# An expert-choice layer of eight experts as one unrolled pipeline

## The diff under test

The loop becomes one stage with all eight experts unrolled. The spreading of the scores and the counting move into that stage: experts 0 and 1 are counted at its start, and expert e + 2 while expert e is worked on. A second one-hot, `scaled`, carries the score in place of the one; its transposes return the rows, so that the sums of all experts can collect in one PSUM tile, `psY`, and X is added to once at the end. The weights have three buffers in place of two. The copies of `rank`, `score` and the biases at the head of each turn are gone.

```diff
@@ -2132,6 +2132,8 @@
 def expert_choice(nc, K, X, arrays, specs, own, ahead):
+    RING = 3
     with pool(nc, "l2f") as p:
         xn = p.sb("xn", [P, NT, C])
         xnT = p.sb("xnT", [P, KC, NTOK])
@@ -2139,152 +2141,192 @@
             own = ChoosingExperts(nc, p, arrays, specs)
             load(nc, own.loads)
         w, sources = own.w, own.sources
-        W1, W2 = ([first, p.sb(f"W{i + 1}_1", first.shape)] for i, first in enumerate(own.first))
+        W1, W2 = ([first, *[p.sb(f"W{i + 1}_{n}", first.shape) for n in range(1, RING)]] for i, first in enumerate(own.first))
         score = p.sb("score", [P, E, NT])
-        rank = p.sb("rank", [P, E * NT])
         over = p.sb("over", [P, E, NT])
         same = p.sb("same", [P, E, NT])
-        scores = p.sb("scores", [P, E, NTOK])
-        junk = p.sb("junk", [P, 2, NTOK])
...
+        rank = p.sb("rank", [P, E, NT])
+        scores = p.sb("scores", [P, 2, NTOK])
+        junk = p.sb("junk", [P, 2 * NT, NTOK])
         place = p.sb("place", [P, NT, P])
-        placeT = p.sb("placeT", [P, NT, P])
+        scaled = p.sb("scaled", [P, NT, P])
+        placeT = p.sb("placeT", [P, 2, NT, P])
         exT = p.sb("exT", [P, KC, P])
         hT = p.sb("hT", [P, FC, P])
         rows = p.sb("rows", [P, C])
-        flat_score = score[:].rearrange("p e t -> p (e t)")
-        with turns(nc, E // 2) as pair:
-            e = pair * 2
...
+        zero = p.sb("zero", [1, 512])
+        normalize(nc, K, X, xn, xnT, 1e-5)
+        gemms(nc, K, project_rows(w["gate"], E, xnT, lambda t: (lambda ps, step: nc.scalar.activation(score[:, :, t], ps, ACT.Sigmoid)), "s"))
+        with pool(nc, "l2e") as p2:
+            psB = p2.ps("psB", [P, NTOK])
+            psX = p2.ps("psX", [P, 2 * KC, P])
+            psP = p2.ps("psP", [P, NT, P])
+            psH = p2.ps("psH", [P, 2, 4, P])
+            psR = p2.ps("psR", [P, 512])
+            psY = p2.ps("psY", [P, NT, C])
+            with stage(nc, "spread", "spread_copied", "counted", "ranked", "placed", "scaled_ready", "gathered", "gathered_copied", "turned", "turned_copied",
+                       "inner_ready", "gelu_ready", "rows_ready", "rows_copied", "returned", "added", "cleared", *[f"loaded{i}" for i in range(RING)]) as \
+                    (block, spread, spread_copied, counted, ranked, placed, scaled_ready, gathered, gathered_copied, turned, turned_copied,
+                     inner_ready, gelu_ready, rows_ready, rows_copied, returned, added, cleared, *loaded):
+                @block.sync
+                def _(sp):
+                    for e in range(1, E):
+                        if e >= RING:
+                            sp.wait_ge(rows_ready, e - RING + 1)
+                        for dst, src in zip((W1[e % RING][:], W2[e % RING][:]), sources(e)):
+                            sp.dma_start(dst, src).then_inc(loaded[e % RING], 16)
+                    for i in range(RING):
+                        sp.wait_ge(loaded[i], 32 * len(range(i or RING, E, RING)))
+                @block.tensor
+                def _(pe):
+                    def spread_scores(e):
+                        if e:
+                            pe.wait_ge(spread_copied, e)
+                        for t in range(NT):
+                            last = nc.tensor.transpose(psB[:, t * P:(t + 1) * P], score[:, e, t:t + 1].to_broadcast([P, P]), K["ident"])
+                        last.then_inc(spread, 1)
+                    def gather(e):
+                        pe.wait_ge(placed, e + 1)
+                        for k in range(KC):
+                            for t in range(NT):
+                                last = nc.tensor.matmul(psX[:, k, :], xn[:, t, k * P:(k + 1) * P], place[:, t, :], start=t == 0, stop=t == NT - 1)
+                        last.then_inc(gathered, 1)
+                        pe.wait_ge(scaled_ready, e + 1)
+                        if e:
+                            pe.wait_ge(turned_copied, e)
+                        for t in range(NT):
+                            last = nc.tensor.transpose(psP[:, t, :], scaled[:, t, :], K["ident"])
+                        last.then_inc(turned, 1)
+                    def inner(e):
+                        pe.wait_ge(gathered_copied, e + 1)
+                        if e:
+                            pe.wait_ge(loaded[e % RING], 32 * len(range(e % RING or RING, e + 1, RING)))
+                        for f in range(FC):
                             for k in range(KC):
-                                for t in range(NT):
-                                    last = nc.tensor.matmul(psX[:, k, :], xn[:, t, k * P:(k + 1) * P], place[:, t, :], start=t == 0, stop=t == NT - 1)
-                            last.then_inc(gathered, 1)
...
+                                last = nc.tensor.matmul(psH[:, f // 4, f % 4, :], W1[e % RING][:, k, f * P:(f + 1) * P], exT[:, k, :], start=k == 0, stop=k == KC - 1)
+                            if f % 4 == 3:
+                                last.then_inc(inner_ready, 1)
+                    def outer(e):
+                        pe.wait_ge(gelu_ready, FC * (e + 1))
+                        for f in range(FC):
+                            nc.tensor.matmul(psR[:, 0:C], hT[:, f, :], W2[e % RING][:, f, :], start=f == 0, stop=False)
+                        nc.tensor.matmul(psR[:, 0:C], K["ones"][0:1, :], w["b2"][0:1, e * C:(e + 1) * C], start=False, stop=True).then_inc(rows_ready, 1)
+                    def give_back(e):
+                        pe.wait_ge(rows_copied, e + 1)
+                        pe.wait_ge(turned_copied, e + 1)
+                        for t in range(NT):
+                            last = nc.tensor.matmul(psY[:, t, :], placeT[:, e % 2, t, :], rows[:], start=False, stop=False)
+                        last.then_inc(returned, 1)
+                    def add_zero(first):
+                        for t in range(0, NT, 2):
+                            last = nc.tensor.matmul(psY[:, t:t + 2, :].rearrange("p t c -> p (t c)"), zero[:, 0:P], zero[:], start=first, stop=not first)
+                        return last
+                    spread_scores(0)
+                    spread_scores(1)
+                    pe.wait_ge(cleared, 1)
+                    add_zero(True)
+                    gather(0)
+                    for e in range(E):
+                        inner(e)
+                        if e:
+                            give_back(e - 1)
+                        if e + 2 < E:
+                            spread_scores(e + 2)
+                        if e + 1 < E:
+                            gather(e + 1)
+                        outer(e)
+                    give_back(E - 1)
+                    add_zero(False).then_inc(returned, 1)
+                @block.gpsimd
+                def _(gp):
+                    nc.gpsimd.memset(zero[:], 0.0).then_inc(cleared, 1)
+                @block.scalar
+                def _(act):
+                    def copy_scores(e):
+                        act.wait_ge(spread, e + 1)
+                        if e >= 2:
+                            act.wait_ge(ranked, e - 1)
+                        nc.scalar.copy(scores[:, e % 2, :], psB[:]).then_inc(spread_copied, 1)
+                    def copy_turned(e):
+                        act.wait_ge(turned, e + 1)
+                        if e >= 2:
+                            act.wait_ge(returned, e - 1)
+                        nc.scalar.copy(placeT[:, e % 2, :, :], psP[:]).then_inc(turned_copied, 1)
+                    copy_scores(0)
+                    copy_scores(1)
+                    copy_turned(0)
+                    for e in range(E):
+                        for f in range(FC):
+                            act.wait_ge(inner_ready, 2 * e + f // 4 + 1)
+                            nc.scalar.activation(hT[:, f, :], psH[:, f // 4, f % 4, :], ACT.Gelu, bias=w["b1"][:, e * FC + f:e * FC + f + 1]).then_inc(gelu_ready, 1)
+                        if e + 2 < E:
+                            copy_scores(e + 2)
+                        if e + 1 < E:
+                            copy_turned(e + 1)
+                @block.vector
+                def _(dve):
+                    def count(e):
+                        dve.wait_ge(spread_copied, e + 1)
+                        if e:
+                            dve.wait_ge(counted, 2 * NT * e)
+                        for t in range(NT):
+                            nc.vector.tensor_scalar(junk[:, 2 * t, :], scores[:, e % 2, :], score[:, e, t:t + 1], 0.0, ALU.is_gt, ALU.add,
+                                                    accum_out=over[:, e, t:t + 1]).then_inc(counted, 1)
+                            nc.vector.scalar_tensor_tensor(out=junk[:, 2 * t + 1, :], in0=scores[:, e % 2, :], scalar=score[:, e, t:t + 1], in1=w["before"][:, t, :],
+                                                           op0=ALU.is_equal, op1=ALU.mult, accum_out=same[:, e, t:t + 1]).then_inc(counted, 1)
```

(68 more changed lines are left out.)

## What the kernel has to compute

```python
def _L2_ffn_ref(x, Wg, W1, b1, W2, b2):
    B, L, H, E, FF, C = (4, 512, 256, 8, 1024, 2)
    b, l, h = x.shape
    e = Wg.shape[1]
    n = b * l
    k = min(max(int(n * C / e), 1), n)
    xt = x.reshape(n, h)
    S = jax.nn.sigmoid(xt @ Wg).T
    G, I = jax.lax.top_k(S, k)
    ex = xt[I]
    hid = jax.nn.gelu(jnp.einsum('ekh,ehf->ekf', ex, W1) + b1[:, None, :], approximate=False)
    out = (jnp.einsum('ekf,efh->ekh', hid, W2) + b2[:, None, :]) * G[..., None]
    new_x = jnp.zeros_like(xt).at[I.reshape(-1)].add(out.reshape(-1, h))
    return new_x.reshape(b, l, h)
```

## Baseline

| what | value |
|---|---|
| median of three runs | 3189.82 us (3188.66 to 3192.22) |
| the profiled execution's own time | 3189.07 us |
| its span in the trace | 3187.0 us |
| mean granted TensorE clock over the span | 0.869 |
| busy over the span: TensorE (PE) | 2593.7 us, 81% |
| busy over the span: VectorE (DVE) | 1587.6 us, 50% |
| busy over the span: ScalarE (ACT) | 1091.4 us, 34% |

### One profiled run, no edit

The page is one execution under the profiler, slowest core; times in us unless marked ns, Lnnn a source line. Parts: engine busy times, 40 slices in busy tenths (PEclk is TensorE's granted clock), DMA queues, the critical chain, the costliest instruction groups (busy, mean ns, idle before and its releaser), DMA issues. The chain is left out here.

```text
span 3187.0 us, 39222 instructions
## 1 busy us (share of the span) xinstructions
PE 2593.7 (81%) x14860; PEld 1455.0 (46%) x14864; DVE 1587.6 (50%) x2500; ACT 1091.4 (34%) x1994; POOL 273.4 (9%) x576
## 2 busy tenths in 40 slices
PE   2999998779999795999996597685873849888778
PEld 1344444355555463444443354251222635646347
DVE  3777875221111153888882875235986223232423
ACT  2566666121111031577772253122221213211210
POOL 0452000000000000000000451000000000000000
PEclk7899999879999998899998567886775979988889
DMA  7885541211222179565530000201000342010200
GB/s 205 192 208 116 95 83 19 81 40 40 79 79 79 73 252 247 118 122 111 100 46 26 10 1 0 75 1 54 1 0 27 132 171 106 31 53 1 87 0 7
DMA packets 122183, 252.50 MB, mean 79 GB/s; under 512 B 12182, under 2 KB 93782, under 8 KB 109654
## 3 DMA queue, kind: packets, MB, share of 16 engines
q1 hardware_dynamic: 117836, 233.10, 28.0%
q10 hardware_dynamic: 4176, 17.11, 1.4%
HBM read 205.24 MB, written 44.92 MB: 78 GB/s over the span
## 5 line engine op out<-in xcount | busy, mean ns | idle before, releaser
L659 DVE TENSOR_REDUCE sta_parts<-sta_psA 128x1 f32<-128x1024 f32 x544 | 625.6, 1187 | 194.2 <-PE sta_psA L575 192.5
L717 ACT ACTIVATE sta_probs<-sta_psS 128x512 f32<-128x512 f32 x1056 | 576.0, 597 | 274.8 <-PE sta_psS L586 272.8
L586 PE MATMUL sta_psS<-L_xattn_qS,L_xattn_kst 99*128 99x256 bf16 x2112 | 356.1, 278 | 11.3 <-ACT sta_probs L717 6.6
L575 PE MATMUL sta_psA<-L_xattn_kst,L_xattn_qS 99*128 99x512 bf16 x1088 | 293.3, 387 | 54.0 <-PEq L59 39.3
L586 PEld LDWEIGHTS sta_psS<-L_xattn_qS,L_xattn_kst 99*128 99x128 bf16 x2112 | 161.4, 98 | 259.0 <-ACT sta_probs L717 183.3
L596 PE MATMUL sta_psO<-sta_probs,L_xattna_V 128*32 128x256 f32 x2560 | 190.8, 386 | 0.0
L575 PEld LDWEIGHTS sta_psA<-L_xattn_kst,L_xattn_qS 99*128 99x128 bf16 x1088 | 104.2, 99 | 138.6 <-DVE sta_parts L659 45.9
L1524 DVE TENSOR_TENSOR l0f_hT<-exp_psG,l0f_gel 128x512 f32<-128x512 f32 x72 | 49.8, 691 | 204.5 <-PE exp_psG L1493 204.5
L199 ACT ACT_TABLE_LOAD x14 | 18.0, 1283 | 362.3 <-PEq L59 362.3
L1509 ACT ACTIVATE l0f_gel<-exp_psA 128x512 f32<-128x512 f32 x72 | 43.0, 597 | 275.2 <-PE exp_psA L1490 275.2
L2086 PE MATMUL l2t_psY<-l2t_hc,top_consts_weights 128*128 128x512 f32 x128 | 94.8, 861 | 28.5 <-DVE l2t_hc L2122 28.5
(11 more groups left out here) (581 smaller groups left out, 4258.7 us busy)
## 6 DMA issues: line engine op xcount, KB each, us to landing
L_xattn_kst<-L_xattn_keys SPq DMA_DIRECT2D x192, 136.0 KB
L_xattn_kst<-L_xattn_keys SPq DMA_DIRECT2D x192, 128.0 KB
L_xattn_values<-prj_rows SPq DMA_DIRECT2D x64, 256.0 KB, 3.7
grp_W<-in_W SPq DMA_DIRECT2D x15, 1024.0 KB, 7.1
l0f_W<-in_W SPq DMA_DIRECT2D x12, 1024.0 KB, 7.3
L_xattn_keys<-prj_parts SPq DMA_DIRECT2D x32, 384.0 KB, 3.9
L_xattna_V<-in_ctxV SPq DMA_DIRECT2D x5, 2048.0 KB, 11.6
L_xattna_V<-L_xattn_values SPq DMA_DIRECT2D x5, 2048.0 KB, 10.2
```

The lines of the kernel that those rows point to most:

```text
L575: last = nc.tensor.matmul(psA[:, u % 2, col:col + rhs.shape[1]], lhsT, rhs, start=True, stop=True)
L586: last = nc.tensor.matmul(psS[:, at % 2, j * T:(j + 1) * T], lhsT, rhs, start=True, stop=True)
L659: nc.vector.tensor_reduce(into(parts[:, u // n % 2]), view(psA[:, u % 2, :]), AX.X, ALU.max).then_inc(max_taken, 1)
L717: nc.scalar.activation(probs[:, u % NP, i * 512:(i + 1) * 512], psS[:, at % 2, :], ACT.Exp, scale=scale).then_inc(probs_ready, 1)
```

## On the chip

Change in run time: -2.4%.

The changed kernel takes 3112.03 us (median of four, 3110.16 to 3120.56) against 3189.24 us for the kernel before (median of four, 3187.0 to 3192.22). The ratio is 0.976 with a 95% interval of 0.9748 to 0.9772: 77.2 us less.

The account below looks back on a forecast made before the run. TensorE was taken to set the period, 12.8 us an expert against VectorE's 8.7. Terms of 9, 17, 88 and 5 us made the layer 119 us in place of 187, 68 off: 3122 us, range 3112 to 3137.

Parts of the forecast that it names:

- The mechanism: In the layer's expert pipeline, TensorE sets the period, about 12.8 us an expert, with VectorE's 8.7 us beside it.
- The hidden counts: VectorE's 47 us of counting alone shrinks to the first expert's 5.9 us; later counts run beside TensorE's layers.
- each turn's barrier and first gather: In the old loop's four turns, 133 us or 16.6 an expert, TensorE waits here; no separate size given.
- Spreading and first count: Start of the layer, before the first expert's work: about 9 us.
- the first expert: First expert in the layer: about 17 us, as TensorE starts slowly and waits for the second count.
- the tail: End of the layer: return, zero matmuls and addition, 5 us.
- the other seven experts: Experts after the first in the layer: about 12.5 us each, 88 us together.
- The prediction's sum for one expert: TensorE's gather, two layers, bias, return, transposes and spreads for an expert: near 12.8 us.
- The rival: New waits chain the layer's engines serially: 24 us an expert, 12 us more, 3202 us; chance of slower 0.02.

## Looking back

### Why the prediction was right

**Main cause.** Predicted were 3122 us, between 3112 and 3137; measured were 3112.03. The mechanism was right; that the number fell inside the range, by 0.03 us, is luck, since two of the four executions (3110.16 and 3111.22 us) lie below it. The layer's chain of waits became one dense stream of TensorE work: the layer took 187.09 us before and 115.55 after, TensorE's idle time in it fell from 72.7 us to 6.5, and in the steady part TensorE has work in 61.19 of 61.19 us at the full granted clock, 12.24 us an expert. That this work sets the pace was shown by taking some away: without the second layer's bias matmul the period fell from 12.24 to 11.41 us and no gap appeared.

**The split of the 71.5 us.** Two builds, one and two steps back from the changed kernel, divide what the layer gained, by one traced execution of each (the second gather alone moved by 1.6 us between kernels with the clock):

| step | layer, us | gain, us |
|---|---|---|
| before | 187.09 | |
| unrolled, one-hots made ahead, sums in PSUM; all counts still first, TensorE in the old order | 159.35 | 27.7 |
| the new order: next gather and last return inside an expert's work | 148.22 | 11.1 |
| counts of later experts beside TensorE | 115.55 | 32.7 |

**The hidden counts.** The prediction took 47 us of counting by VectorE alone down to one expert's 5.9 us, with the rest under TensorE's work at no cost. That held: with all counts ahead of the pipeline the layer was 32.7 us longer, and each expert no shorter than by the 0.44 us of its spreading. It is less than the 41 us of the counts themselves, because counting takes 5.6 us an expert in the new form (39 us for seven), TensorE waits 2.19 us for the second count and ran the gather after it 1.65 us longer than the 1.95 at the full clock, and six spreads of 0.44 us now stand in the pipeline. The Trainium skill (Perfetto Trace Analysis, Optimization Strategy) says that interleaving regimes whose most-contended engine differs may help; this trace agrees, with 32.7 us.

**The head of a turn and its slow clock.** The prediction named waits at each turn's barrier and first gather without a price of their own. With the low clock after them they were the larger part of what the loop itself cost: 18.4 us, against 11.1 for the order of the matmuls. The head of the third turn in the kernel before, as rows and then as windows:

```profile
2520.06 0.92 DVE L2286 SCALAR_TENSOR_TENSOR top_X<-l2e_psY,l2f_sc,top_X 128x256 f32<-128x256 f32 x2 [0.36 <-PE l2e_psY L2241]
2522.43 0.17 DVE L2260 COPY l2f_rk<-l2f_rank 128x8 f32 x1 [1.45 <-PEq L78]
...
2523.26 0.87 DVE L2271 TENSOR_SCALAR l2f_place<-grp_L_ffn_weights,l2f_rk 128x128 f32<-128x128 f32 x4
2524.19 3.40 PE L2209 MATMUL l2e_psX<-l2f_place,l2f_xn 128*128 128x128 f32 x16 [3.74 <-DVE l2f_place L2271]
...
2520.50:2524.20 3.70, 0.01 (x1) 0.01 (x1) 2.15 (x10) 0.00 (x0) 0.00 (x0) 0.92 0.17 18
...
2524.20:2527.30 3.10, 3.10 (x15) 3.10 (x16) 0.00 (x0) 0.00 (x0) 0.00 (x0) 0.54 0.97 380
2527.30:2531.70 4.40, 4.32 (x39) 4.08 (x38) 1.30 (x5) 3.54 (x5) 0.00 (x0) 1.00 0.58 194
```

TensorE is idle 3.74 us, and the barrier is only part of it: VectorE finishes the addition to X (0.5 us), is idle 1.45 us at the barrier, makes the copies (0.8) and then the one-hot (0.9). After that the granted clock is 0.54, close to the lower level of 1.2 GHz, and the gather takes 3.40 us where the second one of the turn, at the full 2.4 GHz, takes 1.95. With the loop unrolled, all counts first and TensorE in the old order, a pair took 26.61 us and the turns before 32.8 to 34.1. From the first gather on that build was 18.4 us shorter than the loop. By its rows 13.0 of them are the three later heads (6.16 us from a turn's last return to the next gather, 1.84 in the build), 5.6 are the first gather, transposes and first layer after them, which the loop ran in part at the low clock, and the rest nearly cancels. What the barrier, the copies and the late one-hot cost each was not tried. The pairs' remaining gaps, 0.52 us at a return and 1.23 at a Gelu, left the clock at 1.00:

```profile
2452.70:2551.00 98.30, 89.25 (x567) 77.56 (x565) 17.28 (x63) 21.20 (x67) 0.00 (x0) 1.00 0.32 108
```

A gap between these sizes went both ways: the 2.19 us before the second expert's gather were followed by a clock of 0.53 in the changed kernel and of 1.00 in the two kernels without the bias and with the sums in X. The Trainium skill (TensorE: Matmul & The Clock Gate, Loop structure matters more than you think) gives as the bad loop one with a long wait for a DMA between matmuls, after which they run at the low clock, and says that copies out of PSUM don't break dense matmuls. Here the long wait was for the barrier and VectorE and not for a DMA; the low clock after it and the full clock in the pairs agree with that section. Before the first gather the build gained another 9.3 us: counting began 1.74 us after the first spreading in place of 7.06, since one expert's scores are enough to begin with; eight counts took 44.7 us and not 47.0; and the copies at the head of the turn are gone.

**The term that was mis-sized.** The prediction said 119 us for the layer and 68 us off; it was 115.55 and 71.5. Spreading and first count were put at 9 us and took 8.35; the first expert at 17 and took 18.8; the tail at 5 and took 5.7. The first expert's excess is for the most part its second gather at the low clock. The larger error is in the other seven experts, 88 us expected at 12.5 each and 82.7 measured. The prediction's sum for one expert added the rows' durations, 12.8 us, although a row's end overlaps the next one's start by 0.1 to 0.2 us; from start to start the same stages make 12.24. And the last two are shorter, 3.0 us together: the seventh, 11.80 us, has no spreading in its stretch, and the eighth, 9.68 us, no gather, transposes or spreading.

**What stood outside the sum.** The kernel gained 77.2 us, 9.2 more than the 68 forecast: 3.5 in the layer as profiled, and 5.7 outside it. The stretch behind the layer was 4.05 us shorter in the profiled execution (596.43 against 600.48 us). In the traces of the six kernels it took 596.4 to 603.9 us with the same instructions, and a granted clock that differs in places. That spread of 7.5 us is twice the layer's error, and no reading of the layer could have given it.

**The parts that brought little.** The prediction credited the sums in PSUM with nothing of their own, and rightly for the pipeline: with an addition to X after each expert five periods still took 61.19 us, since VectorE had room. Whether they help the whole kernel stays open: that build took 3116.7 us, in spite of a layer 3.7 us shorter, and the difference to the changed kernel is not clear of the noise. In the old order they weren't tried alone. The third weight buffer wasn't tried by itself; no row of TensorE in the five periods waits for a load.

**The rival.** That the new waits would chain the engines one after the other, 24 us an expert, did not happen: an expert takes 12.24 us, and in the steady part no matmul waits on another engine.

### What to carry to other kernels

Add up each engine's work for one round from start to start, not from rows' durations; where one engine's sum is largest, order the others' work ahead (here by two rounds) so that it never waits, and expect the round to cost that sum (12.24 us here, with VectorE at 8.1). A barrier with work at the head of each turn can cost more than its gap, because of the clock after it: 3.7 us idle was followed by a first gather 1.1 to 1.8 us longer in each of three turns. When a change is worth a few us in a kernel of 3 ms, compare the stretch that was changed, since the unchanged stretch behind it moved by up to 7.5 us between kernels.

### What the hardware showed beyond that

- A bias added by a matmul of one row isn't cheap: its two passes of 256 columns took 0.62 us from start to start, where the 16 passes before it took 3.55 us (0.22 each), and taking it away shortened the period by 0.82 us. Its weight load and the next one each show 0.33 us of idle time before them that ends on nothing that the profile shows.
- VectorE's count of a token tile took 1.46 us from start to start with one wait for each tile and 1.34 us with a scratch tile for each and one wait for each expert; the instructions' own durations are the same, 0.75 us.
- With the same instructions, a later attention stretch of 796 matmuls took 115.0 us at a granted clock of 0.90, 115.8 to 116.1 us at 0.88 and 118.9 to 119.3 us at 0.86 (one trace of each of six kernels). What decides it was not found.
